# A new written order of merged instruction streams in a two-layer perceiver block

## The diff under test

The four texts are written anew. TensorE's loses its 21 f; all other letters keep their counts on every engine, and the functions that they call, the buffers and the semaphores stay. GpSimd's text is unchanged in the lines shown by the diff, as are SyncE's transfers. A part of the texts, TensorE's around the unread matmuls, ScalarE's around the chain of batch 1, and TensorE's end:

```diff
 MERGED = (
...
-    "b 2T b 5V 2T 6V 2b 2V b T b 4V b 2T 2V b 13V 4b 3f b a 2f b 2a b 2a 6f b 6f 4b f b 3f 6a 12S a 2S a 8S a 2S 5a "
-    "S 4a 8S 4a S a 3S V a V 4S 3V S 4a 2V a V 6S a 18V a 10V O 10V a O 5a 18V 3S O 6S O 22S e 12S 5V 5S 33V O 3V O "
...
-    "2A 2M B 2M y N B 3N 2M 2A y 2N y M B M y 2N 2B 2M N y 2N 2M 2A 2N y B 2N 2M y B 2A 2M y B 2M B 4N 2M B 4N M y M "
-    "y 2M 4N",
...
+    "11V 10S b 4S 2b S 2b 18S 2T 4S 2V 2b S V 2T S V 3b V b V T 2V S 2V T b 2S b 2V 5S 2V S V T 2V b 2V T 5V 3b 2T 3V "
+    "2b 2V 2b V b 3V b T 2V T 4V b 3V 2T b 6V b V b 2T b 4V b 11V 5b a b 2a b 2a 6b 6a 11S a 2S a 9S a 2S 3a 3S 2a S "
+    "4a 4S 2a S 2a 2S a S a 4S 4V 2a 2V 2S 2a S V a 5S V a 24V a 2O 8V a 4V a 6V 2a V 2a 13V 4S O 13S O 14S e 11S 4V "
...
+    "2A 2B 3N 2M N M B 2A y 2N M B M 2N M y B 2N y 2A y 3M y B 4N 3M 2A M y 2B 2N y 2M 2A B M B N M y 2N 2M 2N 2B 3N "
+    "4M y 2N y 2M 4N",
...
-    "2H C 4E H 4C b 2H E C 2H 5E H 4b 2H 3b H b E H 2E 2b 2H 2b 2H 7b a 2b a b 3C a 5C 8a C 2E 2a C a C a E C a 3E 2a "
-    "C a C a E 2C E a 8E a 9C E C 2E C E 2C 2E C 2E C e C e 4E e E 4e E e 2E v 2e 5r 2q 3r 2p 2A 3p v 2B v 2A 2p N v "
...
+    "2H 3E 2H 2E 2b C 2H 2C E H 2E H 3E b H 5b H 2b 2H 3E b 2H 3b 2H 7b a 2b a b 3C a 5C 2a C 6a 3E 2a C a C a C a "
+    "3E 2a C a C a E C E C a 8E a 9C 2E C E C E 3C E e 2E 2C E e 8E 7e 2r e r q r q 4r 2p 2A p v 2p 2v A 2B A p 2v p "
...
```

## The computation

```python
ln = lambda x: (x - mean(x)) / sqrt(var(x) + 1e-5)
x += softmax((q(ln(x)) @ k(ctx).T) / 32) @ ctx                  # step 1: cross-attention, 4096 keys
x += linear_attention(ln(x)) @ Wo.T + bo                        # step 2: 64 heads of 4, cumulative sums over rows
x += feed_forward(ln(x))                                        # step 3: below
x += softmax((q(ln(x)) @ k(ctx).T) / 16) @ v(ctx)               # step 4: cross-attention, 4096 keys
x += sum_h softmax((xn @ Q_h.T) @ (xn @ K_h.T).T / 16) @ xn @ VO_h     # step 5: 16 low-rank heads, xn = ln(x)
x += ffn(ln(x))                                                 # step 6: attention over the two batches, LN,
                                                                #   8 experts of 64 slots, LN
def feed_forward(x):
    g = sigmoid(global_net(mean(x, rows)))                      # gelu, gelu
    out = x
    for _ in range(3):
        t = sigmoid(gelu(gelu(gelu(out @ w1 + b1) @ w2 + b2) @ w3 + b3) @ w4 + b4)
        out += (0.1 + ar * (0.7 * g + 0.3 * t - 0.5) * 2) * twist(out)
    return out
```

## Baseline

| what | value |
|---|---|
| time, median of 3 runs | 510.64 us (509.96 to 511.84) |
| profiled execution, from its first to its last instruction | 509.5 us |
| mean granted TensorE clock, as a share of full speed | 0.992 |
| TensorE busy | 485.5 us (95%), 3354 matmuls |
| VectorE, ScalarE, GpSimd busy | 343.9, 271.6, 127.7 us |
| chain that ended last | TensorE 69%, VectorE 13%, ScalarE 7% |

### Profiler output for the unedited kernel

How to read it: one execution, slowest core, us unless ns; L and a number is a source line. 1 busy time by engine, 2 the same in 40 slices (tenths; PEclk the granted TensorE clock), 3 DMA queues, 4 the chain that set the end, 5 groups by cost and what they waited for, 6 DMA issues and landing times.

```text
span 509.5 us, 9055 instructions
## 1 busy us (share of the span) xinstructions
PE 485.5 (95%) x3354; PEld 331.8 (65%) x3354; DVE 343.9 (68%) x846; ACT 271.6 (53%) x601; POOL 127.7 (25%) x107
## 2 busy tenths in 40 slices
PE   9999999999999998999999999999999998999992
PEld 7666565557665555456545588888888787874551
DVE  4664745897456957566376587877899788764335
ACT  3878761837842238880167257978976353312111
POOL 2872411110001001454046830322302021210003
PEclk9999999999999999999999999999999999989998
DMA  8994770000000100475658840313169004792001
GB/s 288 285 321 78 177 155 0 1 0 3 1 0 2 31 1 1 91 116 103 148 162 147 146 165 1 86 43 84 41 171 391 3 2 144 241 361 81 1 2 41
DMA packets 79003, 52.42 MB, mean 103 GB/s; under 512 B 52464, under 2 KB 74992, under 8 KB 78832
## 3 DMA queue, kind: packets, MB, share of 16 engines
q1 hardware_dynamic: 78528, 51.11, 37.4%
q10 hardware_dynamic: 432, 0.73, 0.5%
HBM read 38.73 MB, written 0.52 MB: 77 GB/s over the span
## 4 chain that ended last, share of the span: by engine, by line
PE 69%; DVE 13%; ACT 7%; DMA 4%; issue 3%; POOL 2%; SPq 0%; DVEq 0%; ACTq 0%; POOLq 0%
PE ps L663 10%; PE ps L829 8%; PE ps L811 8%; PE ps L697 6%; PE ps L699 3%; PE ps L1041 3%; PE ps L1070 3%; PE ps L796 3%; PE ps L680 3%; PE ps L783 2%; PE ps L731 2%; PE ps L488 2%; ACT arena L1207 2%; DMA ctx_tr<-in_ctx 2%; DMA pt<-arena 2%
## 5 line engine op out<-in xcount | busy, mean ns | idle before, releaser
L663 PE MATMUL ps<-ctx_tr,qtl 128*128 128x512 f16 x384 | 89.4, 379 | 0.5 <-ACT arena L1222 0.4
L1222 ACT ACTIVATE arena<-ps 128x512 f32<-128x512 f32 x64 | 37.8, 595 | 63.3 <-PE ps L663 62.1
L663 PEld LDWEIGHTS ps<-ctx_tr,qtl 128*128 128x128 f16 x384 | 36.7, 98 | 41.3 <-issue 2.2
L697 PE MATMUL ps<-ctx_nat,pt 128*128 128x512 f16 x152 | 52.0, 379 | 1.8 <-DVE pt L1752 1.1
L829 PE MATMUL ps<-arena,ctx_tr 128*128 128x256 f16 x384 | 47.9, 273 | 1.7 <-DVE ctx_tr L1925 1.6
L1438 POOL TENSOR_TENSOR rstd<-mv,small 128x2 f32<-128x2 f32 x13 | 9.3, 712 | 159.0 <-DVE mv L1583 155.7
L1476 POOL TENSOR_TENSOR arena<-arena 128x512 f16<-128x512 f32 x32 | 38.2, 1206 | 38.6 <-DVE arena L1761 38.6
L1207 ACT ACTIVATE arena<-arena,small 128x512 f32<-128x512 f32 x64 | 45.4, 713 | 3.8 <-DVE small L1747 3.7
L1738 DVE TENSOR_REDUCE mx<-arena 128x1 f32<-128x512 f32 x64 | 40.5, 676 | 3.3 <-ACT arena L1222 3.0
L829 PEld LDWEIGHTS ps<-arena,ctx_tr 128*128 128x128 f16 x384 | 36.5, 98 | 8.9 <-DVE ctx_tr L1925 2.7
L699 PE MATMUL ps<-ctx_nat,pt 128*128 128x256 f16 x152 | 41.4, 273 | 0.0
(11 more groups left out here) (351 smaller groups left out, 1019.3 us busy)
## 6 DMA issues: line engine op xcount, KB each, us to landing
ctx_nat<-in_w_e SPq DMA_DIRECT2D x8, 1024.0 KB, 11.3
ctx_tr<-in_w_e SPq DMA_DIRECT2D x6, 1024.0 KB, 12.0
work<-in_ctx SPq DMA_DIRECT2D x8, 512.0 KB, 6.5
ctx_tr<-in_ctx SPq DMA_DIRECT2D x8, 512.0 KB, 8.5
work<-in_w_vo SPq DMA_DIRECT2D x8, 512.0 KB, 3.9
ctx_nat<-in_w_l SPq DMA_DIRECT2D x4, 512.0 KB, 4.5
arena<-in_w_e SPq DMA_DIRECT2D x2, 1024.0 KB, 6.9
wts<-in_rows SPq DMA_DIRECT2D x1, 1024.0 KB, 6.8
```

Of the source, the lines that this page charges most:

```text
L663: mm = pe.matmul(ps[:, n % 2, :], qtl[:, qh, d, u * P:(u + 1) * P], CT[:, t0:t0 + KT, kh, d, :], start=(i == 0 and d == 0), stop=(i == 2 a ...
L697: pe.matmul(ps[:, acc, :], pt[:, 0, i * P:(i + 1) * P], CN[:, t].rearrange("p h d -> p (h d)"), start=(c == 0 and i == 0), stop=False, ski ...
L1222: act.activation(S[:, n % SRING, :], ps[:, n % 2, :], ACT.Copy).then_inc(s("score_copied"), 1)
```

## Measured

Slower: a run takes 1.3% more time than it did.

The new order took 516.92 us (516.08 to 517.78) against 511.12 us before: a ratio of 1.0127, with a 95% interval from 1.0101 to 1.0153. It is 5.8 us slower. The profiled execution has a span of 515.9 us against 509.5 us.

A forecast was written before the change was run, and what follows sets the result against it. The prediction took TensorE to carry the kernel, busy 485.5 of 509.5 us. It summed 510.6 - 0.5 - 1.0 = 509.1, with some 0.4 us for smaller waits, to 508.7 us, range 504.0 to 513.0.

The forecast's parts named there:

- The low-rank stage keeps TensorE full, so no order gains anything there.: Low-rank stage after 300 us: TensorE busy 20.00 us of 20 at granted clock 1.00, so no gain from order.
- Elsewhere waits are exchanged: Outside the priced parts, including the low-rank stage's end: waits swap, last split's wait remains; some 0.4 us for smaller waits.
- One or two table loads fewer on ScalarE, 1.0 us: Around the second feed-forward chain: exponentials in fewer groups save one or two table loads, about 1 us of TensorE waits.
- 0.5 us for the unread matmuls: TensorE's merged stretch: taking out 21 unread matmuls gains 0.5 us, as most stand where it would wait anyway.
- The other side, 514.5 us by new head-of-line waits and a lower clock: Four fixed orders misfit, TensorE's clock drops between 155 and 177 us: some 4 us; chance 0.23 for slower by over 0.5%.

## Review

### Why the prediction was wrong

The main cause: the new written order itself makes two stretches longer. With the new texts only up to the low-rank stage the kernel took 513.77 us, with the new texts only from there on 513.54 us, and with neither, the unread matmuls out, 509.21 us. The low-rank stage went from 145.8 us (146.4 us in the old texts without unread matmuls) to 150.1 us, and the second cross-attention from 115.7 us (113.8 and 113.9 us in two later runs of the old text) to 117.7 us. A smaller loss lies ahead of both: the feed-forward of batch 0 starts a cycle at about 150 us, before any unread matmul, and this start lies between 148.9 and 150.0 us in four traces of the old text there, between 150.2 and 150.7 us in four of the new. All four new ones show a wait of TensorE for VectorE of 0.7 us at 112 us, and no old one does. Leaving out the unread matmuls gave some time back.

- **"The low-rank stage keeps TensorE full, so no order gains anything there."** With this the prediction put the stage at nothing, and this step failed: where no order can gain, one can still lose. In the old profile TensorE was full, but VectorE was busy 16.05 of 20 us from 320 to 340 us, and TensorE needs its normalisations and splits (of a value into an fp16 high half and an fp16 rest) in time. The new order puts VectorE's normalisations beside GpSimd's subtractions and additions: seven of 64 ran at over 1.3 times the shortest, against one before, and their group rose from 21.5 to 25.0 us. With GpSimd's instructions cut to a few columns the group was back at 21.5 us and the new low-rank stage fell to 147.0 us, while the old one stayed at 145.8 us: 3.1 of the 4.3 us go with GpSimd's work. All waits of TensorE listed in that stage ended with VectorE and none with GpSimd, so by the trace they come by way of VectorE's instructions that are held. The other 1.2 us are spread, and no run took them apart.
- **"Elsewhere waits are exchanged", with 0.4 us to gain.** This step failed with the one before: in the second cross-attention TensorE's listed waits add up to 6.7 us in the new order, against 5.1 us in the profile before and 3.6 us in each of the two later runs of the old text. The new order puts dependent steps nearer to what they wait for. Between two cycles of the second feed-forward chain TensorE's old text has eight score steps in a row, the new one four, and TensorE waits 1.0 us for the chain's update at 201 us; behind the chain's end it goes straight to the closing transposes of the attention, where ten value steps stood before, and waits 0.7 and 0.5 us. These waits stand in all four traces of the new text there and in none of the old, also with GpSimd's instructions cut (114.4 us against 111.7 us in the old order). So most of the difference is not GpSimd's. The longest wait, 1.4 us at 236 us, is: it stands behind two normalisations of VectorE that took 2.39 us beside two GpSimd subtractions. It was 0.7 us in the old order, and with GpSimd's work cut it is gone in both. The three engines' texts were not changed one at a time, so it stays open which of them brings how much.
- **One or two table loads fewer on ScalarE, 1.0 us.** There are six between 180 and 230 us in both kernels, so none was saved. What changed is what stands between two of them. The timeline of ScalarE, before:

```profile
198.84 1.28 ACT L1207 ACT_TABLE_LOAD   x1
200.14 0.72 ACT L1207 ACTIVATE arena<-arena,small 128x512 f32<-128x512 f32 x1
...
200.86 0.70 ACT L1207 ACTIVATE arena<-arena,small 128x512 f32<-128x512 f32 x1
...
201.67 1.28 ACT L1159 ACT_TABLE_LOAD   x1
```

  And after:

```profile
199.46 1.28 ACT L1207 ACT_TABLE_LOAD   x1
200.75 0.72 ACT L1207 ACTIVATE arena<-arena,small 128x512 f32<-128x512 f32 x1
...
201.47 0.71 ACT L1207 ACTIVATE arena<-arena,small 128x512 f32<-128x512 f32 x1
...
202.18 0.71 ACT L1207 ACTIVATE arena<-arena,small 128x512 f32<-128x512 f32 x1
...
203.00 1.28 ACT L1159 ACT_TABLE_LOAD   x1
```

  A third exponential of 0.71 us stands ahead of the chain's Gelu, and TensorE waits 1.3 us for that Gelu in one piece (1.0 us before). Two shorter waits of the kind went, so the total fell from 1.5 to 1.3 us: 0.2 us in place of the 1.0 us that the sum counts. The prediction counted the groups in the written text as changes of function; the trace shows as many loads, and a longer queue.
- **0.5 us for the unread matmuls.** The direction was right. Out alone, they brought 509.21 against 510.72 us, 1.5 us with an interval from 0.4 to 2.6 us. In the stretch that held them the two traces differ by 0.2 us (1.1 us ahead at its start, 1.3 us at its end); the rest of that profile's lead is at other places, so the 0.2 us is what the trace puts down to them. The 0.5 us of the sum lie between the two.
- **The other side, 514.5 us by new head-of-line waits and a lower clock.** It priced both together at some 4 us; the kernel lost 5.8 us. The waits came, in part by a way that the prediction doesn't name: VectorE's instructions that are held beside GpSimd's. The clock did not fall: the granted clock from 140 to 240 us is 1.00 in every window of the new profile.

### What to carry to other kernels

A stage in which one engine is full has little to gain from another order, and it can still lose, as the 4.3 us of the low-rank stage show. Advice that no run here tried: before a written order is changed, list for each piece how long its input was ready ahead of it, and price the ones that come closer. Group instructions to save a change of function only after counting the changes in the trace, because a longer group is a longer queue for the chain behind it. Compare the mean and the shortest time of an instruction group. Here a mean well above the shortest (699 against 412 ns) was the sign that another engine held some of its instructions, and an order moves that too.

### What the hardware showed that was not expected

Some of VectorE's instructions whose operands all lie in SBUF were held while GpSimd worked, to GpSimd's end. Line 1761 took about 427 ns alone and up to 1380 ns beside GpSimd's subtraction in the kernel before. In the new order its long ones ended 0.28 to 0.29 us after GpSimd's instruction and those of line 1862 0.15 us after it; with no GpSimd instruction beside them none took over 428 and 354 ns. Others were not held: the row maxima of the scores (line 1738, SBUF to SBUF) took 669 to 687 ns, though 28 of the 64 ran while GpSimd worked. The cut of GpSimd's work brought the mean of line 1761 from 699 to 480 ns in the new order and that of line 1862 from 432 to 378 ns:

```profile
L1863 DVE TENSOR_SCALAR ctx_tr<-ctx_tr,small 128x256 f32<-128x256 f32 x64 | 21.5, 378 | 1.1
...
L1762 DVE TENSOR_SCALAR arena<-arena 128x512 f16<-128x512 f32 x32 | 15.0, 480 | 10.9 <-ACT arena L1207 8.1 <-DMA pt<-arena 1.9 <-DMA arena<-arena 0.7
```

(The cut adds one line to the program, so the groups carry the next line's number.) The Trainium skill, "SBUF — State Buffer", section "Who interferes with whom", describes this as one pair of ports that VectorE and GpSimd share, which whoever starts first holds for the whole instruction. The trace agrees: around 396 us VectorE's pair ended 0.15 us after GpSimd's instruction (398.22 and 398.07 us).

The clock fell once more in some profiles than in others. In the window from 440 to 460 us the mean granted clock is 0.91 in the kernel before and 1.00 in the old order without unread matmuls, where TensorE is busy 18.86 and 18.83 of the 20 us. A mean of 0.91 over 20 us is about 3.6 us (20 x 2 x 0.09) at the lower level of 1.2 GHz, in place of 2.4 GHz. The new order's profile shows 0.91 there too, so it is no part of the difference between the two profiles; what brings it was not looked for.
